# A decoder layer with a selective scan: full-width scores, a one-pass step projection, and ScalarE in runs of one function

## The diff under test

- Scores: queries are laid out so that two head groups of one sequence fill 128 columns of the array; half as many, full-width matmuls make the scores, and the values read them in the new arrangement. The value projection too becomes full width, over a context held twice in SBUF.
- Step projection: its weights are prepared as one float32r matrix that also takes the bias; `dt_proj` multiplies by `bc`, which now holds the low rows too, in one pass. It is made twice for each half: once for ScalarE's |step|, once for VectorE's max(step, 0) + ln term. ScalarE's ReLU part goes; `make_du` is one instruction for both halves.
- One chunk (not two) is summed on TensorE.
- ScalarE's order has longer runs of one function; the skip term stays on ScalarE, at another place. The explicit load of the gelu table at the end of an iteration goes. The orders of TensorE, VectorE and GpSimd are new as well, and the first two iterations have orders of their own.
- The tokens are loaded straight into `x1`, several small tiles move into a parameter area that is free after setup, and the setup has more small steps.

```diff
-SUMS_ON_PE = 2
+SUMS_ON_PE = 1
...
-           "z0", "z1", "h17", "h19", "h21", "h23"]
-ODD_AFTER_OTHER = [1, 9, 17]
+           "z0", "z1", "h17", "h19", "dr0", "dr1", "h21", "h23"]
+ODD_AFTER_OTHER = [1, 9, 17, 21]
...
+                "dr0": (dt_done, 2, 1), "dr1": (dt_done, 2, 2),
...
                 for g in range(2):
-                    for s in range(2):
-                        q = qm[:, 2 * u + g, (t % 2) * P + s * SEQ:(t % 2) * P + (s + 1) * SEQ]
-                        k = km[:, :, t * P + s * SEQ:t * P + (s + 1) * SEQ]
-                        mm = pe.matmul(a_bank(name)[s * SEQ:(s + 1) * SEQ, g * 256:(g + 1) * 256],
-                                       q, k, start=True, stop=True)
+                    b = 2 * t + u
+                    mm = pe.matmul(a_bank(name)[:, g * 256:(g + 1) * 256],
+                                   qm[:, g, b % 4].rearrange("p g t -> p (g t)"), km[:, :, b * SEQ:(b + 1) * SEQ],
+                                   start=True, stop=True)
...
-                    for r in range(2):
-                        mm = pe.matmul(a_bank(name)[r * SEQ:(r + 1) * SEQ, k * P:(k + 1) * P],
-                                       ctxs[:, b * SEQ:(b + 1) * SEQ], pc("wv"), start=True, stop=True)
+                    mm = pe.matmul(a_bank(name)[:, k * P:(k + 1) * P], ctxs[:, b].rearrange("p r t -> p (r t)"),
+                                   pc("wv"), start=True, stop=True)
...
-            def dt_proj(it, F, h):
-                wait_bank_read(pe, it, f"dt{h}")
-                if h == 0:
-                    pe.wait_ge(low_done, at(F, 1, 1))
-                pe.matmul(f_ps[:], pc("w_dt_rows", h * P, (h + 1) * P),
-                          att_cols, start=True, stop=True).then_inc(f_filled, 1)
+            def dt_proj(it, F, q, h, again):
+                wait_bank_read(pe, it, f"dr{h}" if again else f"dt{h}")
+                if not again and h == 0:
+                    pe.wait_ge(split_done, at(F, 2, 2))
+                pe.matmul(f_ps[:], w_dt_r[:, h * P:(h + 1) * P], bc[:, q, :], start=True, stop=True).then_inc(f_filled, 1)
...
-            def softplus_part(F, p, h, k):
-                if h == 0 and k == 0:
+            def softplus_abs(F, p, h):
+                if h == 0:
                     act.wait_ge(input_done, at(F - 1, NSTATE, 0))
-                if k == 0:
-                    act.wait_ge(f_filled, at(F, NF, 2 + h))
-                act.activation((du if k else dt)[:, p, h, :], f_ps[:], ACT.Abs if k else ACT.Relu,
-                               bias=pc("b_dt", h, h + 1)).then_inc(sp_parts, 1)
+                act.wait_ge(f_filled, f_count(F, f"dt{h}"))
+                act.activation(du[:, p, h, :], f_ps[:], ACT.Abs).then_inc(sp_abs, 1)
...
-                dve.tensor_tensor(dt[:, p, h, :], dt[:, p, h, :], du[:, p, h, :], ALU.add).then_inc(dt_done, 1)
-
-            def make_du(F, p, h):
-                dve.wait_ge(dt_done, at(F, 2, h + 1))
-                dve.tensor_tensor(du[:, p, h, :], dt[:, p, h, :], xc[:, p, h, :], ALU.mult).then_inc(du_done, 1)
+                dve.wait_ge(f_filled, f_count(F, f"dr{h}"))
+                dve.scalar_tensor_tensor(dt[:, p, h, :], f_ps[:], 0.0, du[:, p, h, :], ALU.max, ALU.add)\
+                    .then_inc(dt_done, 1)
+
+            def make_du(F, p):
+                dve.wait_ge(dt_done, at(F, 2, 2))
+                dve.tensor_tensor(du[:, p], dt[:, p], xc[:, p], ALU.mult).then_inc(du_done, 2)
```

TensorE's order after, around the repeated step projection:

```diff
+                    if M is not None:
+                        hidden(it, M, 20)
+                    if F is not None:
+                        dt_proj(it, F, p, 0, True)
+                    if A is not None:
+                        values(it, A, 3, 0)
+                        values(it, A, 3, 1)
+                    if F is not None:
+                        dt_proj(it, F, p, 1, True)
+                    if X is not None:
+                        x_tap(it, X, 1 - p, 0, 0)
+                    if S is not None:
+                        sum_states(S, 12)
+                    if M is not None:
+                        hidden(it, M, 21)
```

More of the change, by code:

```diff
@@ L260, in m_count, with f_count @@
             return at(c, len(OF_M), OF_M.index(name) + 1)
+        def f_count(c, name):
+            return at(c, NF, ("xp", "dt0", "dt1", "dr0", "dr1").index(name) + 1)
         def summed_on_pe(S):
@@ L621, in iteration @@
[L621 to L636, removed]
@@ L1041, in iteration @@
                         x2t_copy(M)
+                    if O is not None:
+                        gelu(O, 26)
                     if A is not None:
@@ L1184, in iteration @@
                         pt_copy(A, 2, 0)
+                    if S is not None:
+                        step_decay(S, 1 - p, 14, 0)
+                        step_decay(S, 1 - p, 14, 1)
+                    if A is not None:
+                        exp_probs(A, 3)
                         pt_copy(A, 2, 1)
-                        exp_probs(A, 3)
                     if S is not None:
                         z_copy(S, 1)
+                    if M is not None:
+                        gelu(M, 16)
+                        gelu(M, 17)
+                    if A is not None:
+                        pt_copy(A, 3, 0)
+                    if S is not None:
+                        step_decay(S, 1 - p, 15, 0)
+                        step_decay(S, 1 - p, 15, 1)
                     if F is not None:
@@ L1545, in iteration @@
-                if S is not None:
-                    scan_input(S, 1 - p, 14)
-                if A is not None:
-                    normalise(A, 3, F)
-                if S is not None:
-                    scan(S, 14)
-                if M is not None:
-                    combine(M, 1 - p, 3)
-                if S is not None:
-                    scan_input(S, 1 - p, 15)
-                    scan(S, 15)
-                if M is not None:
-                    combine(M, 1 - p, 4)
-                if A is not None:
-                    add_x2(A)
-                    ln_stats(A, 1, x2, x2_added, at(A, 1, 1))
+                if it == 0:
+                    if F is not None:
+                        split_b(F, p)
+                        add_dt(F, p, 0)
+                        add_dt(F, p, 1)
+                        make_du(F, p)
+                elif it == 1:
+                    if S is not None:
+                        scan_input(S, 1 - p, 0)
+                        scan(S, 0)
+                        scan_input(S, 1 - p, 1)
+                        scan(S, 1)
+                        scan_input(S, 1 - p, 2)
+                        scan(S, 2)
+                        scan_input(S, 1 - p, 3)
+                    if F is not None:
+                        split_b(F, p)
+                    if S is not None:
+                        scan(S, 3)
+                        scan_input(S, 1 - p, 4)
+                        scan(S, 4)
+                        scan_input(S, 1 - p, 5)
+                        scan(S, 5)
+                        scan_input(S, 1 - p, 6)
+                        scan(S, 6)
+                        scan_input(S, 1 - p, 7)
+                        scan(S, 7)
+                        scan_input(S, 1 - p, 8)
+                        scan(S, 8)
+                        scan_input(S, 1 - p, 9)
+                        scan(S, 9)
+                        scan_input(S, 1 - p, 10)
+                        scan(S, 10)
+                        scan_input(S, 1 - p, 11)
+                        scan(S, 11)
+                        scan_input(S, 1 - p, 12)
+                    if F is not None:
+                        add_dt(F, p, 0)
+                    if S is not None:
+                        scan(S, 12)
+                        scan_input(S, 1 - p, 13)
+                        scan(S, 13)
+                    if F is not None:
+                        add_dt(F, p, 1)
+                    if S is not None:
+                        scan_input(S, 1 - p, 14)
+                        scan(S, 14)
+                        scan_input(S, 1 - p, 15)
+                    if F is not None:
+                        make_du(F, p)
+                    if S is not None:
+                        scan(S, 15)
+                else:
+                    if S is not None:
+                        scan_input(S, 1 - p, 0)
+                        scan(S, 0)
+                        scan_input(S, 1 - p, 1)
+                        scan(S, 1)
+                    if A is not None:
+                        gate(A, p)
+                    if O is not None:
+                        combine(O, p, 5)
+                    if S is not None:
+                        scan_input(S, 1 - p, 2)
+                        scan(S, 2)
+                    if M is not None:
+                        copy_logits(M)
+                    if S is not None:
+                        scan_input(S, 1 - p, 3)
+                    if M is not None:
+                        choose_experts(M)
+                    if A is not None:
```

(191 more changed lines are left out.)

1075 lines of the change are left out of this document (583 added, 492 removed).

## The program it belongs to

```python
def mamba(x):                                  # 256 inner channels, 16 states
    x_in, z = split(x @ W_in.T)
    xc = silu(conv4(x_in) + conv_b)
    dt_lo, B, C = split(xc @ W_xp.T, [8, 24])
    dt = softplus(dt_lo @ W_dt.T + b_dt)
    h[t] = exp(dt * A) * h[t-1] + dt * B * xc  # for each channel and state
    y = sum_n(h * C) + xc * D
    return (y * silu(z)) @ W_out.T

def cross_attention(q, ctx):                   # 16 heads of 8
    p = softmax(q_heads @ k_heads.T / sqrt(8))
    return (p @ v_heads) @ wo.T + bo

def experts(x):                                # 8 experts, 512 hidden, the best 2 weighted
    h = gelu(x @ fc1_w[e].T + fc1_b[e])
    return sum_e(combine[e] * (h @ fc2_w[e].T + fc2_b[e]))

x = layernorm(x + mamba(x))
x = layernorm(x + cross_attention(x, ctx))
x = layernorm(x + experts(x))
```

## The kernel as it stood

| what | value |
|---|---|
| time, median of 3 | 1738.62 us (1738.52 to 1741.22) |
| profiled execution | 1743.06 us, span 1741.3 us |
| TensorE matmul busy | 1634.2 us, 94% |
| TensorE weight load busy | 1219.4 us, 70% |
| VectorE busy | 1503.5 us, 86% |
| ScalarE busy | 1508.2 us, 87% |
| GpSimd busy | 1270.3 us, 73% |
| chain that ended last | ScalarE 47%, TensorE 23%, VectorE 16%, issue 9%, GpSimd 3% |

### Its profile

The page is one execution under the profiler, slowest core; times in us unless marked ns, Lnnn a source line. Parts: engine busy times, 40 slices in busy tenths (PEclk is TensorE's granted clock), DMA queues, the critical chain, the costliest instruction groups (busy, mean ns, idle before and its releaser), DMA issues.

```text
span 1741.3 us, 30853 instructions
## 1 busy us (share of the span) xinstructions
PE 1634.2 (94%) x11560; PEld 1219.4 (70%) x11560; DVE 1503.5 (86%) x2288; ACT 1508.2 (87%) x2329; POOL 1270.3 (73%) x711
## 2 busy tenths in 40 slices
PE   6788699999999999999999999999999998999997
PEld 2334367777777777777777777777777776777886
DVE  6999998998989899999989899998999999994321
ACT  5666589999999999999999999999999998987652
POOL 0645588797969789797978889797978979793000
PEclk9989899999999999999999999999999999999999
DMA  4212021121212111121211112111212111110000
GB/s 169 77 45 75 27 65 50 50 68 43 62 50 58 41 62 61 45 64 47 67 35 59 56 59 65 44 62 44 68 31 63 61 50 62 44 55 1 7 1 13
DMA packets 47172, 91.62 MB, mean 53 GB/s; under 512 B 5424, under 2 KB 5424, under 8 KB 46768
## 3 DMA queue, kind: packets, MB, share of 16 engines
q1 hardware_dynamic: 47024, 89.66, 16.4%
HBM read 84.92 MB, written 4.72 MB: 51 GB/s over the span
## 4 chain that ended last, share of the span: by engine, by line
ACT 47%; PE 23%; DVE 16%; issue 9%; POOL 3%; DVEq 0%; ACTq 0%; POOLq 0%
ACT decay L867 10%; ACT hid L876 8%; PE y_ps L404 6%; ACT L867 5%; DVE state L1392 5%; DVE in_ps L1385 4%; ACT L876 4%; PE a_ps L429 3%; DVE du L1442 3%; ACT x L882 2%; PE h_ps L392 2%; POOL state L1589 2%; ACT km L905 2%; PE h_ps L394 2%; PE h_ps L393 1%
## 5 line engine op out<-in xcount | busy, mean ns | idle before, releaser
L1589 POOL TENSOR_TENSOR state<-state,c_all 128x1024 f32<-128x1024 f32 x256 | 628.9, 2461 | 232.6 <-DVE state L1392 230.8
L1392 DVE TENSOR_TENSOR_SCAN state<-decay,in_ps 128x1024 f32<-128x1024 f32 x256 | 584.4, 2283 | 26.5 <-ACT decay L867 10.2
L1602 POOL TENSOR_TENSOR ysum<-ysum,state 128x1024 f32<-128x1024 f32 x224 | 538.8, 2405 | 20.8 <-DVE ysum L1411 2.4
L404 PEld LDWEIGHTS y_ps<-w2s,hid 128*128 128x128 f32 x4096 | 492.4, 192 | 57.6 <-issue 37.3
L404 PE MATMUL y_ps<-w2s,hid 128*128 128x128 f32 x4096 | 514.9, 277 | 9.8 <-DVE acc L1376 7.8
L867 ACT ACTIVATE decay<-dt,par 128x504 f32<-128x504 f32 x512 | 336.0, 705 | 12.8 <-DVE state L1392 11.6
L1385 DVE TENSOR_TENSOR in_ps<-b_ps,du 128x1024 f32<-128x1024 f32 x256 | 313.4, 1224 | 24.4 <-PE b_ps L595 21.6
L876 ACT ACTIVATE hid<-h_ps,par 128x512 f32<-128x512 f32 x256 | 176.0, 688 | 81.6 <-PE h_ps L394 80.2
L876 ACT ACTIVATE hid<-f_ps,par 128x512 f32<-128x512 f32 x256 | 176.0, 687 | 5.9 <-PE f_ps L394 5.4
L1376 DVE SCALAR_TENSOR_TENSOR acc<-y_ps,par,acc 128x128 f32<-128x128 f32 x448 | 124.8, 341 | 63.3 <-PE y_ps L404 63.3
L595 PE MATMUL b_ps<-bc,select_r 128*128 128x512 f32 x256 | 142.0, 555 | 25.3 <-DVE in_ps L1385 25.2
(11 more groups left out here) (145 smaller groups left out, 2688.7 us busy)
## 6 DMA issues: line engine op xcount, KB each, us to landing
c_all<-c_rows SPq DMA_DIRECT2D x256, 256.0 KB, 3.2
xt<-x_t SPq DMA_DIRECT2D x16, 256.0 KB, 2.7
ctxs<-ctx_t SPq DMA_DIRECT2D x16, 256.0 KB, 3.8
xtok<-x_tok SPq DMA_DIRECT2D x16, 256.0 KB, 4.3
out<-acc SPq DMA_DIRECT2D x16, 256.0 KB, 3.5
hid<-w SPq DMA_DIRECT2D x1, 2048.0 KB, 9.7
w2s<-w SPq DMA_DIRECT2D x1, 2048.0 KB, 14.1
par<-params SPq DMA_DIRECT2D x1, 1005.5 KB, 4.8
```

The costliest lines, as they stand in the source:

```text
L404: mm = pe.matmul(y_ps[:, t * P:(t + 1) * P], hid[:, u % HID_RING, t * P:(t + 1) * P], w2s[:, u * D:(u + 1) * D], start=j == 0, stop=j == H ...
L1392: dve.tensor_tensor_scan(state_of(S, n).rearrange("p h t -> p (h t)"), decay[:, n % DECAY_RING].rearrange("p h t -> p (h t)"), in_ps[:].re ...
L1589: pool.tensor_tensor(h, h, c_all[:, n % C_RING, :].unsqueeze(1).to_broadcast([P, HALVES, TOK]), ALU.mult).then_inc(prod_done, 1)
L1602: pool.tensor_tensor(ysum[:, q], ysum[:, q], state_of(S, n), ALU.add).then_inc(add_done, 1)
```

## Expected

Full iterations were taken as ScalarE-bound, other engines close, with TensorE the next limit; 3 us off each of about 13 iterations, 39 us, plus a few from the first ones, gave 1697 us (1662 to 1728 in 8 of 10 cases).

## Timing with the edit

The kernel now needs 2.2% less time.

The changed kernel took 1701.8 us (1701.08 to 1703.6), the kernel before 1739.92 us beside it: a ratio of 0.9781, 95% interval 0.9764 to 0.9798, so 38 us less. The profiled execution has a span of 1700.0 us, against 1741.3.

The account below looks back on a forecast made before the run.

Parts of the forecast that it names:

- few more: Shorter first iterations, where one chunk's sums go from TensorE to GpSimd: a few us beyond the full iterations' 39 us.
- ScalarE binds the old kernel: Full iterations: ScalarE's 94.7 us become about 88, by 5.1 us of table loads and 1.3 us of ReLU.
- TensorE hardly gains: Scores: half-width halves already overlap (125 ns busy each, full width about 300), no return; one-pass step projection saves under 1 us.
- TensorE's work limits the changed kernel: Full iterations: TensorE's 96.6 us become the limit, part of it stretch, so ScalarE's 6.4 us are not all cashed.
- VectorE loses 1 to 2 us: Sum into dt reads PSUM once, du becomes one instruction: 1 to 2 us off VectorE's 92 an iteration.
- The second pass ties VectorE and TensorE: Repeated step projection, late in iteration: TensorE may stand 3 us more, about 1775 us; slower by over 0.2%: 0.12.

## Afterwards

### Why the total was right and part of the reasoning was not

**The total.** 1697 us were forecast, 1662 to 1728; 1701.8 were measured, 2.2% less than before. Of an iteration 3 us were forecast to go and 2.2 went (99.00 to 96.77); the thirteen iterations for which 39 us were forecast gave 27.8. The first iterations gave 9.6 us and the last ones 3.9, more than the "few more" that the forecast allowed. So the total came near in part by luck: what the full iterations fell short was made up outside them. The 9.6 us hang on the parts that also count in the full iterations: the mark that the changed kernel reaches at 300.7 us (310.3 before) came at 312.5 with the ReLU back on ScalarE, and at 306.7 with ScalarE's runs split again.

**The main cause.** As the runs and traces read, the changed kernel is faster because the step's two sums no longer wait for GpSimd, together with full-width scores and orders made for both. Putting back one part at a time costs as much as the gain of 38 us or a good share of it. With the ReLU back on ScalarE, both inputs of the sums so back in SBUF and the second pass left out, a sum took 2315 ns instead of 691, the period was 100.36 us and the kernel took 1756.35 us, 51 more by the ratios. The sums and the product behind them then keep VectorE 4.2 us longer in an iteration, near the 3.6 us by which the period grew; ScalarE's two instructions more were not told apart from this. With ScalarE's runs split again it took 1763.61 us, with scores and values in halves 1718.56, and with all its parts in the old orders 1799 to 1807. These losses do not add up to the gain, as the new orders have little room for any engine to be late.

The old kernel was held, as its traces read, by hand-offs between VectorE and GpSimd. Taking 4.9 us of an iteration from ScalarE, 2.2 from VectorE (with and without the former) or 7.6 (32 matmuls of 0.24) from TensorE (with the first) left its period at 99.01 to 99.13 us. The step's sums had both inputs in SBUF, and ended each time 0.4 to 0.6 us after GpSimd began its next instruction. In the old kernel and these four variants VectorE came to the first sum 58.5 to 59.6 us after a common mark, and to the product behind the sums at 65.4 to 65.5 us in every one: there its lead was lost. That GpSimd's run of 57 us without a wait closes this loop is argued from the traces and not shown: no run took work from GpSimd, and the work taken from VectorE lay ahead of the sums, so its work behind them may be a part of the loop.

**ScalarE binds the old kernel: this step failed.** The forecast read it from the chain of waits (47% ScalarE) and counted 5.1 us of table loads and 1.3 us of ReLU as the source of the gain. The count was right: ScalarE fell from 94.7 to 88.5 us an iteration. But the old kernel with merged runs alone, 12 loads instead of 16, took 1743.35 us beside 1742.44. A chain shows one path that ended last; here others were as long, which the chain alone does not tell. The loads matter in the changed kernel, where putting four back cost 58 us: TensorE then stands 2.6 us for the exponentials of the scores and is granted 0.83 of its clock in those 10 us.

**TensorE hardly gains: this step failed in size.** The forecast set the busy time of half-width instructions (125 ns each) against that of a full-width one in a group by itself (300 ns), and saw no return. With halves put back the changed kernel lost 13.6 us, 1.2 us of a period. The busy time of a lone group holds modelled ends. The pace at which such instructions follow each other on the chain of the kernel before, 0.43 us for two full-width ones and 1.88 us for sixteen halves, would have said 1.72 against 1.88 for eight against sixteen, 0.64 us an iteration for the scores. The value projection takes 0.89 us in full width on the chain of the changed kernel, and 1.02 in halves on the chain of the run with them, twice an iteration, 0.26 us more. Together this estimate gives 0.9 of the 1.2 us. Whether TensorE's work limits the changed kernel, as was forecast, stays open: no run took work from TensorE there.

**VectorE loses 1 to 2 us: right in direction.** The two sums and du fell by 2 x (1237 - 691) + (2 x 1755 - 2218) = 2.4 us, VectorE's busy time as a whole by 1.1 us an iteration. That the sums were waiting for GpSimd was missed.

**The second pass ties VectorE and TensorE: right.** In the changed kernel each waits about 0.8 us for the other there, once an iteration. This was named as the way to a slower kernel, 1775 us, and in the old orders it went that way: TensorE stood 3.5 us at the second pass, a part of the 7.1 us by which the period was longer than the changed kernel's, and the kernel took 1799 to 1807 us. The new orders set other work between the passes.

### What to carry to other kernels

Before a gain is booked to the engine on the chain that ended last, look for a second path as long: when relief of one engine leaves the period where it was, follow two traces side by side from a common mark, and see where the lead of the one disappears. An elementwise VectorE instruction whose time varies (1.2 to 2.3 us for the same shape) while GpSimd is busy has waiting in it; give it one operand in PSUM, or try it where GpSimd rests (which was not tried here). And where every engine has a fixed order, parts and orders have to be changed together: parts alone can cost more than they save.

### What was not expected of the hardware

The same sum of two 128x512 tiles took 1237 ns in the kernel before, 1346 to 1868 ns in three relieved variants of it, and 2315 ns in the changed kernel with the ReLU back on ScalarE, by when it fell against GpSimd's instructions of 2.4 us; GpSimd's own were drawn out to 2.6 to 2.8 us beside it. And a wait of TensorE costs more than itself: where it stood 2.6 to 3.5 us it was granted 0.83 of its clock over the 10 us around the wait, in four runs (ScalarE's runs split again, the ReLU back on ScalarE, the old kernel with less TensorE work, and all parts in the old orders), while the changed kernel shows 1.00 over 400 to 1300 us. Behind such a wait eight matmuls took 1.80 us that take 1.05 at the full clock.
